# A graph network's second edge loop writes its sums every 1024 edges instead of every 512, and two operands move to PSUM

## The chip, the cores and the metric

One core of a Trainium2 chip runs the whole program. The metric is the device time of one execution in microseconds; the kernel before and the kernel after are run on the same chip, several times each.

## The reference

Two layers over a graph of 12,500 nodes and 212,500 edges, sorted by their target node `dst`. Each node has one edge to itself.

```
y = x @ weight[r]                    for 8 relations r
x1 = layernorm(x + segment_sum(y[type, dst], src) + bias)

a  = x1[src] @ W1a[:128] + edge_attr @ W1a[128:] + b1a      # 256 wide
h  = relu(group_norm(a));  h = relu(group_norm(h @ W1b + b1b))   # 128 wide, 8 groups
agg = segment_sum(h, dst) / count(dst)
out = layernorm(x1 + relu(group_norm([x1, agg] @ W2a + b2a)) @ W2b + b2b)
```

All of it is float32. A group norm subtracts the mean of each of 8 groups of a row (the kernel has centred the weights ahead, so no mean is subtracted in the loops) and multiplies by the reciprocal of the root of the mean square.

## The kernel before

Edges are worked on in quads: `QT` = 4 tiles of `P` = 128 edges, 512 edges a quad, `Q` = 416 quads. Four phases run one after the other.

`phase_tables` multiplies the nodes by the 8 relation weights into a table `y` in HBM, sorts the edges by source, and works out for every edge its number within a window of nodes: `src_rel` (by source, within `SPAN` = 256) for the first loop, `rel` (by target, within `WIDTH` = 64 of the first target of the quad) for the second. `step` says how many nodes the first target of a quad lies after that of the quad before. If all numbers fit, a flag `windowed` makes both loops take their windowed branch, and only that is described here.

`phase_edges0`, the first loop, is software-pipelined by `pipeline`: in step t each engine handles quads t minus a lag, and each engine writes out its own order with semaphores.
- GpSimd gathers 128 rows of `y` at a time, four gathers a quad, by an indirect DMA (L738); its slots (4 quads) come free when TensorE has used them.
- VectorE writes one-hot matrices: `picks` (L770, 128 x 4 x 256, `iota` compared with `src_rel`) for this loop, and `hot` (L774, 128 x 4 x 64, `iota` compared with `rel`; L776, 64 more columns that shift the window, `apart` compared with `step`) for the second loop. `iota`, `apart`, `src_rel`, `rel` and `step` lie in SBUF.
- TensorE multiplies edge attributes by `W1a` (L609) and `vals` by `picks` into a span of 256 nodes (L830).
- VectorE adds the span to the running sums `acc` in SBUF (L785), two instructions a quad.
- ScalarE copies the products of L609 out (L616) and writes the gathers' indices (L869).
- SP, the queue of plain DMAs, loads attributes (L598), stores the products of quad t-3 (L602) and `hot` of quad t-3 (L700). VectorE writes slot q mod 4 of `hot` after the store of quad q-4 has landed.
- Once in four steps a tile of 128 nodes that is complete is normalised and multiplied (L621 to L689; L639 is VectorE's sum of squares, L645 ScalarE's root).

`phase_edges1`, the second loop, is pipelined in the same way. A quad goes through: loads and gathers of `xa` (L1027, lag 1), the add (L1171, VectorE), squares (L1100, ScalarE), sums of squares (L1164, VectorE), root (L1117, ScalarE), reciprocal (L1178, VectorE, both norms of a step in one instruction), scaling (L1190, VectorE: `a` in SBUF times `rs` in SBUF), eight transposes (L1042, TensorE), relu (L1111, ScalarE), product with `W1b` (L1065 to L1068, TensorE), the second norm in the same way (L1135, L1158, L1104, L1178, L1184, L1050, L1123), back transposes (L1058, L1129), and the merge: `hot` transposed times `h` (L1082) plus the carried sums of the window before, shifted by the last 64 columns of `hot` (L1085), into one bank `psM`. ScalarE copies it to `window_sums` (L1143), and SP writes these 64 rows at the first target of the quad (L998), each write after the one before has landed. TensorE's order within a step is L1042, L1050, L1058, L1065 to L1068, L1082, L1085. VectorE's is L1158, L1164, L1171, L1178, L1184, L1190.

`phase_nodes2` reads the sums and works out the nodes' output in 28 pieces.

Of the kernel before, what the change touches and what calls it, by code (L numbers as in the profile page):

```python
# [53 lines left out]
WINDOW = QE  # L54
WIDTH = 64
HOT = (QT + 1) * WIDTH
# [480 lines left out]
def phase_edges0(nc, k):  # L537
# [5 lines left out]
    with ExitStack() as ctx:  # L543
# [5 lines left out]
        hot = sb("e0_hot", [P, DEEP, HOT], FP32)  # L549
# [16 lines left out]
        ps_xa = ctx.enter_context(nc.psum_tensor("e0_ps_xa", [P, 2, H], FP32))  # L566
        ps = ps_span[:].rearrange("p r (j c) -> p r j c", c=C)
# [13 lines left out]
        hot_ready, hot_stored = sem("e0_hot_ready"), [sem(f"e0_hot_stored{i}") for i in range(DEEP)]  # L581
# [109 lines left out]
        def sync_steps(sp, windowed):  # L691
            for slot, at in spans(sp, SAVE_A if windowed else STORE):
                if (q := at(0)) is not None:
                    load_attributes(sp, slot % RING, q)
                if (q := at(STORE)) is not None:
                    s = at_slot(slot, STORE, DEEP)
                    store_products(sp, s, q)
                    if windowed:
                        sp.wait_ge(hot_ready, (q + 1) * 2)
                        sp.dma_start(k.hot[bass.ds(q, 1)].rearrange("a p m -> (a p) m"), hot[:, s, :]).then_inc(hot_stored[s], 16)  # L700
                if windowed and (i := tile_at(slot, at, SAVE_X1)) is not None:
                    save_x1(sp, i)
                if windowed and (i := tile_at(slot, at, SAVE_A)) is not None:
                    save_node_products(sp, i)
            for slot in range(DEEP):
                sp.wait_ge(a_stored[slot], 16 * (Q // DEEP))
                if windowed:
                    sp.wait_ge(hot_stored[slot], 16 * (Q // DEEP))
# [55 lines left out]
        def vector_steps(dve, windowed):  # L764
            if windowed:
                for slot, at in spans(dve, SCALE):
                    if (q := at(0)) is not None:
                        if had(q, DEEP):
                            dve.wait_ge(spans_ready, q - (DEEP - 1))
                        nc.vector.tensor_tensor(picks[:, slot], k.iota[:].unsqueeze(1).broadcast_to((P, QT, SPAN)),  # L770
                                                spread(k.src_rel[:, bass.ds(q * QT, QT)], P, SPAN), ALU.is_equal).then_inc(picks_ready, 1)
                        if had(q, DEEP):
                            dve.wait_ge(hot_stored[slot], uses(q - DEEP, slot, 16, DEEP))
                        nc.vector.tensor_tensor(hot[:, slot, 0:QT * WIDTH].rearrange("p (j n) -> p j n", j=QT), k.iota[:, 0:WIDTH].unsqueeze(1).broadcast_to((P, QT, WIDTH)),  # L774
                                                spread(k.rel[:, bass.ds(q * QT, QT)], P, WIDTH), ALU.is_equal).then_inc(hot_ready, 1)
                        nc.vector.tensor_tensor(hot[:, slot, QT * WIDTH:HOT].unsqueeze(1), k.apart[:].unsqueeze(1), spread(k.step[:, bass.ds(q, 1)], P, WIDTH),  # L776
                                                ALU.is_equal).then_inc(hot_ready, 1)
# [152 lines left out]
def phase_edges1(nc, k):  # L930
# [3 lines left out]
    with ExitStack() as ctx:  # L934
# [15 lines left out]
        rs = sb("e1_rs", [P, RING, 2, QT * G], FP32)  # L950
        hot = sb("e1_hot", [P, DEEP, HOT], FP32)
# [10 lines left out]
        sd = pb("e1_sd", [P, RING, 2, BANK // (2 * RING)])[:, :, :, 0:QT * G]  # L962
        S = {n: sem(f"e1_{n}_ready") for n in ("a", "sq_a", "ss_a", "sd_a", "rs", "norm_a", "t", "hT", "b", "sq_b", "ss_b", "sd_b", "norm_b",
# [4 lines left out]
        hot_in = [sem(f"e1_hot_in{i}") for i in range(DEEP)]  # L968
# [6 lines left out]
        def sync_steps(sp, windowed):  # L975
            for slot, at in steps(sp, SCATTER):
# [9 lines left out]
                if (q := at(HOTS)) is not None and windowed:  # L986
                    s = at_slot(slot, HOTS, DEEP)
                    if had(q, DEEP):
                        sp.wait_ge(S["sum"], q - (DEEP - 1))
                    sp.dma_start(hot[:, s, :], k.hot[bass.ds(q, 1)].rearrange("a p m -> (a p) m")).then_inc(hot_in[s], 16)  # L990
                if (q := at(SCATTER)) is not None and windowed:
                    s = at_slot(slot, SCATTER)
                    sp.wait_ge(S["out"], q + 1)
                    sp.sem_inc(k.issued, 1)
                    if had(q, 1):
                        sp.wait_ge(added[0], q * 16)
                    first = sp.value_load(k.base_i[0:1, bass.ds(q, 1)], min_val=0, max_val=N)
# [6 lines left out]
            if windowed:  # L1004
                sp.wait_ge(added[0], 16 * Q)
# [27 lines left out]
        def tensor_steps(pe, windowed):  # L1033
            for slot, at in steps(pe, MERGE):
# [35 lines left out]
                if (q := at(MERGE)) is not None:  # L1070
                    s = at_slot(slot, MERGE)
                    pe.wait_ge(S["h"], q + 1)
                    if isinstance(q, int) and q == 0:
                        pe.wait_ge(S["ones"], 2)
                    if had(q, 1):
                        pe.wait_ge(S["out"], q)
                    if windowed:
                        of = at_slot(slot, MERGE, DEEP)
                        pe.wait_ge(hot_in[of], uses(q, of, 16, DEEP))
                        carried = had(q, 1)  # L1080
                        for j in range(QT):
                            last = nc.tensor.matmul(psM[0:WIDTH, 0:SW], hot[:, of, j * WIDTH:(j + 1) * WIDTH], h[:, s, j, :], start=j == 0,  # L1082
                                                    stop=j == QT - 1 and not carried)
                        if carried:
                            last = nc.tensor.matmul(psM[0:WIDTH, 0:SW], hot[:, of, QT * WIDTH:HOT], window_sums[:, 1 - s, :], start=False, stop=True)  # L1085
                    else:
                        pe.wait_ge(S["eq"], q + 1)
# [4 lines left out]
        def scalar_steps(act, windowed):  # L1092
            flat = lambda x: x.rearrange("p j c -> p (j c)")
            for slot, at in steps(act, MERGE):
# [41 lines left out]
                if (q := at(MERGE)) is not None:  # L1136
                    s = at_slot(slot, MERGE)
                    act.wait_ge(S["sum"], q + 1)
                    if had(q, RING):
                        for table in range(1 if windowed else K1):  # L1140
                            act.wait_ge(added[table], (q - 1) * (16 if windowed else 16 * QT // K1))
                    if windowed:
                        nc.scalar.copy(window_sums[0:WIDTH, s, :], psM[0:WIDTH, 0:SW]).then_inc(S["out"], 1)  # L1143
                    else:
                        nc.scalar.copy(merged[:, s, :, 0:C], psM[:].rearrange("p (j c) -> p j c", j=QT)).then_inc(S["out"], 1)

        def vector_steps(dve, windowed):
            groups = lambda x, n: x.rearrange("p (g k) -> p g k", g=n)
            nc.vector.memset(h[:, :, :, C:SW], 1.0).then_inc(S["ones"], 1)
            nc.vector.memset(window_sums[WIDTH:P], 0.0).then_inc(S["ones"], 1)  # L1150
            for slot, at in steps(dve, MERGE):
# [20 lines left out]
                if of_a is not None or of_b is not None:  # L1172
                    if of_a is not None:
                        dve.wait_ge(S["sd_a"], of_a + 1)
                    if of_b is not None:
                        dve.wait_ge(S["sd_b"], of_b + 1)
                    of = slice(0 if of_a is not None else 1, 2 if of_b is not None else 1)
                    nc.vector.reciprocal(rs[:, slot % RING, of, :], sd[:, slot % RING, of, :]).then_inc(S["rs"], 1)  # L1178
                    dve.wait_ge(S["rs"], of_a + 1 if of_a is not None else of_b + (GN_B - GN_A + 1))
                if (q := of_b) is not None:  # L1180
                    s = at_slot(slot, GN_B)
                    if had(q, RING):
                        dve.wait_ge(S["n"], q - 1)
                    nc.vector.tensor_tensor(groups(norm_b[:, s, :], QT * G), psB[:, s].rearrange("p j (g k) -> p (j g) k", g=G),  # L1184
                                            spread(rs[:, slot % RING, 1, :], P, C // G), ALU.mult).then_inc(S["norm_b"], 1)
                if (q := of_a) is not None:
                    s = at_slot(slot, GN_A)
                    if had(q, RING):
# [232 lines left out]
def build(nc, k):  # L1421
# [3 lines left out]
    k.hot = nc.dram_tensor("hot", (Q, P, HOT), FP32, kind="Internal").ap()  # L1425
# [81 lines left out]
```

## Time and profile before

| | |
|---|---|
| median of 3 runs | 5186.16 us (5183.62 to 5208.49) |
| the profiled execution | 5186.69 us, of which the span 5184.9 us |
| mean granted clock of TensorE | 0.955 of full speed |
| busy in the span | TensorE 4463.2 us (86%), VectorE 3737.2 us (72%), ScalarE 2766.9 us (53%), GpSimd 3700.8 us (71%) |
| DMA | 1157.35 MB, mean 223 GB/s |
| first loop's gathers | 340.7 us to 2637.5 us |
| second loop's gathers | 2682.9 us to 4950.4 us |

"Span" is the time from the first to the last instruction. A line of a view names the line of code, the engine, the operation, what it writes and reads, the number of instructions, their busy time and mean, and the idle time of the engine just before them with what ended it. "Issue" is idle time in which the engine waited for nothing that the profile shows. PE is TensorE, DVE VectorE, ACT ScalarE, POOL GpSimd, SPq the queue of SP.

### The profile page before, as it was taken

How to read it: one execution, taken by the hardware profiler on the slowest of the kernel's cores; microseconds unless marked ns; L12 is line 12 of the kernel's file. 1: busy time of each engine (PE TensorE's matmuls, PEld its weight loads, DVE VectorE, ACT ScalarE, POOL GpSimd, SP SyncE). 2: the span in 40 equal slices, each digit the busy share in tenths (PEclk: the TensorE clock that was granted, in tenths of full speed). 3: DMA queues.
4: the chain of work that ended last, by engine and by line, in shares of the span. 5: the costliest groups of instructions: out<-in, count | busy, mean ns of one | idle time of the engine just before them, and what ended most of it. 6: DMA issues, size and time to landing. Idle time of an engine off the chain costs nothing. (4 is left out here: it accounts for less than half of the span.)

```text
span 5184.9 us, 106510 instructions
## 1 busy us (share of the span) xinstructions
PE 4463.2 (86%) x26637; PEld 3620.0 (70%) x26637; DVE 3737.2 (72%) x5575; ACT 2766.9 (53%) x5406; POOL 3700.8 (71%) x3523
## 2 busy tenths in 40 slices
PE   6767777778877777877759999999999999999987
PEld 3345656556655566656638888888888888888866
DVE  8854444444444444444539999999999999999969
ACT  3322222222222222222228888888888888888855
POOL 4637777777777777777757777777777777777710
PEclk8889999999999999999979999999999999999999
DMA  5466777767777777777757777777777777777744
GB/s 215 163 224 221 222 230 232 237 222 239 239 230 231 238 229 243 235 232 231 244 180 218 230 231 230 228 227 230 230 230 228 228 230 230 230 229 227 230 149 157
DMA packets 597886, 1157.35 MB, mean 223 GB/s; under 512 B 162417, under 2 KB 335218, under 8 KB 597042
## 3 DMA queue, kind: packets, MB, share of 16 engines
q1 hardware_dynamic: 462114, 821.76, 48.0%
q0 software_dynamic: 134688, 328.18, 22.0%
q10 hardware_dynamic: 1008, 6.54, 0.3%
q8 instruction: 32, 0.52, 0.0%
q14 instruction: 44, 0.36, 0.0%
HBM read 759.57 MB, written 396.45 MB: 223 GB/s over the span
## 5 line engine op out<-in xcount | busy, mean ns | idle before, releaser
L738 POOL DMA_INDIRECT e_vals<-y_table,e_y_idx x1664 | 1789.9, 1076 | 521.4 <-issue 482.8
L1027 POOL DMA_INDIRECT e_xa<-xa_table,e_xa_idx x1664 | 1760.7, 1058 | 552.2 <-issue 494.4
L616 ACT COPY e_edge_a<-e_ps_a 128x1024 f32<-128x1024 f32 x416 | 421.0, 1012 | 1730.4 <-PE e_ps_a L609 1730.4
L830 PE MATMUL e_ps_span<-e_picks,e_vals 128*128 128x256 f32 x3328 | 899.1, 418 | 509.6 <-DMA e_vals<-y_table,e_y_idx 486.0
L830 PEld LDWEIGHTS e_ps_span<-e_picks,e_vals 128*128 128x128 f32 x3328 | 654.0, 204 | 718.1 <-issue 497.7
L785 DVE TENSOR_TENSOR acc<-e_ps_span,acc 128x256 f32 x832 | 353.6, 425 | 1070.1 <-PE e_ps_span L830 942.6
L609 PE MATMUL e_ps_a<-w1a_e,e_ea 128*128 128x256 f32 x3328 | 817.2, 390 | 15.5 <-DMA e_ea<-in_ea_T 15.5
L609 PEld LDWEIGHTS e_ps_a<-w1a_e,e_ea 128*128 128x128 f32 x3328 | 646.2, 199 | 147.8 <-issue 45.4
L1067 PE MATMUL e_psB<-w1b_c,e_hT 128*128 128x128 f32 x3328 | 688.1, 289 | 0.0
L1068 PE MATMUL e_psB<-w1b_c,e_hT 128*128 128x128 f32 x3328 | 645.4, 276 | 0.0
L1111 ACT ACTIVATE e_hT<-e_psT,gn1a 128x512 f32<-128x512 f32 x832 | 635.1, 763 | 3.6 <-PE e_psT L1042 3.3
L1067 PEld LDWEIGHTS e_psB<-w1b_c,e_hT 128*128 128x128 f32 x3328 | 504.7, 192 | 94.6 <-issue 94.6
L770 DVE TENSOR_TENSOR e_picks<-iota,src_rel 128x1024 f32<-128x1024 f32 x416 | 507.5, 1220 | 24.5 <-issue 24.4
L1171 DVE TENSOR_TENSOR e_a<-e_edge_a,e_xa 128x1024 f32<-128x1024 f32 x416 | 505.0, 1214 | 25.7 <-DMA e_xa<-xa_table,e_xa_idx 20.8
L1190 DVE TENSOR_TENSOR e_norm_a<-e_a,e_rs 128x1024 f32<-128x1024 f32 x416 | 518.1, 1245 | 0.1
L1068 PEld LDWEIGHTS e_psB<-w1b_c,e_hT 128*128 128x128 f32 x3328 | 507.1, 193 | 0.0
L1164 DVE TENSOR_REDUCE e_ss_a<-e_sq_a 128x32 f32<-128x1024 f32 x416 | 502.2, 1207 | 0.0
L1042 PE MATMUL e_psT<-eye,e_norm_a 128*128 128x128 f32 x3328 | 456.8, 281 | 42.8 <-DVE e_norm_a L1190 42.8
L1100 ACT ACTIVATE e_sq_a<-e_a 128x1024 f32<-128x1024 f32 x416 | 440.4, 1059 | 51.0 <-DVE e_a L1171 25.6
L1082 PE MATMUL e_psM<-e_h,e_hot 128*64 128x129 f32 x3328 | 457.9, 279 | 0.4 <-issue 0.4
L1042 PEld LDWEIGHTS e_psT<-eye,e_norm_a 128*128 128x128 f32 x3328 | 358.9, 141 | 116.7 <-issue 73.8
L1082 PEld LDWEIGHTS e_psM<-e_h,e_hot 128*64 128x64 f32 x3328 | 356.5, 136 | 50.5 <-issue 1.1
(208 smaller groups left out, 5787.6 us busy)
## 6 DMA issues: line engine op xcount, KB each, us to landing
edge_a<-e_edge_a SPq DMA_DIRECT2D x416, 512.0 KB
e_edge_a<-edge_a SPq DMA_DIRECT2D x416, 512.0 KB
e_ea<-in_ea_T SPq DMA_DIRECT2D x416, 256.0 KB, 3.0
hot<-e_hot SPq DMA_DIRECT2D x416, 160.0 KB
e_hot<-hot SPq DMA_DIRECT2D x416, 160.0 KB
y_table<-t_y SPq DMA_DIRECT2D x98, 512.0 KB, 2.8
e_vals<-y_table,e_y_idx POOLq DMA_INDIRECT x1664
e_xa<-xa_table,e_xa_idx POOLq DMA_INDIRECT x1664
```

The costliest lines, as they stand in the source:

```text
L609: last = nc.tensor.matmul(ps_a[:, j * H:(j + 1) * H], ea[:, slot, j * P:(j + 1) * P], k.w1a_e[:], start=True, stop=True)
L738: nc.gpsimd.indirect_dma_start(vals[:, slot, j, :], None, k.y.rearrange("n (r c) -> (n r) c", r=R), bass.IndirectOffsetOnAxis(ap=y_idx[:, ...
L770: nc.vector.tensor_tensor(picks[:, slot], k.iota[:].unsqueeze(1).broadcast_to((P, QT, SPAN)), spread(k.src_rel[:, bass.ds(q * QT, QT)], P, ...
L830: last = nc.tensor.matmul(ps_span[:, slot % RING, half * SPAN:(half + 1) * SPAN], vals[:, slot, j, :], picks[:, slot, j, :], start=j % PAI ...
L1027: nc.gpsimd.indirect_dma_start(xa[:, s, j, :], None, k.xa, bass.IndirectOffsetOnAxis(ap=xa_idx[:, s, j:j + 1], axis=0)).then_inc(gathered[ ...
L1042: last = nc.tensor.transpose(psT[:, half, j, :], norm_a[:, s, j * H + half * P:j * H + (half + 1) * P], k.eye[:])
L1067: nc.tensor.matmul(psB[:, s, j, :], hT[:, s, 0, j, :], k.w1b_c[:, 0, :], start=False, stop=False)
L1068: last = nc.tensor.matmul(psB[:, s, j, :], hT[:, s, 1, j, :], k.w1b_c[:, 1, :], start=False, stop=j == QT - 1)
L1082: last = nc.tensor.matmul(psM[0:WIDTH, 0:SW], hot[:, of, j * WIDTH:(j + 1) * WIDTH], h[:, s, j, :], start=j == 0, stop=j == QT - 1 and not ...
L1111: nc.scalar.activation(flat(hT[:, s, half]), flat(psT[:, half]), ACT.Relu, bias=k.gn1a[:, 1, half:half + 1], scale=k.gn1a[:, 0, half:half ...
L1171: nc.vector.tensor_tensor(a[:, s, :], edge_a[:, s, :], xa[:, s].rearrange("p j h -> p (j h)"), ALU.add).then_inc(S["a"], 1)
L1190: nc.vector.tensor_tensor(groups(norm_a[:, s, :], QT * G), groups(a[:, at_slot(slot, GN_A, DEEP), :], QT * G), spread(rs[:, slot % RING, 0 ...
```

## The change

- The window of the second layer's sums becomes two quads, 1024 edges (`QUADS` = 2, 208 windows), and 80 nodes wide. `hot` of a window holds 8 one-hot matrices of 80 columns and one of 80 for the shift: 720 columns, 360 KB, where one of a quad was 320 columns, 160 KB. In both loops its ring has 2 slots of a window instead of 4 of a quad. In the first loop SP stores it at every second step, the step in which VectorE wants the slot again. In the second loop TensorE sums two quads in `psM` before the carried sums are added, and ScalarE copies and SP writes once for two quads. The carry reads 80 rows, so `window_sums` is no longer zeroed below.
- In the first loop `iota` and `apart` are copied to a PSUM bank once, and L770, L774 and L776 read them there.
- In the second loop the roots move from PSUM to SBUF, the reciprocals of the two norms are two instructions, the first norm's are written to PSUM (`rs_a`) and read there by L1190, the second norm's to SBUF (`rs_b`).

```diff
-WINDOW = QE
-WIDTH = 64
-HOT = (QT + 1) * WIDTH
+QUADS = 2
+WINDOW = QUADS * QE
+WIDTH = 80
+HOT = (QUADS * QT + 1) * WIDTH
@@ first loop, SP
-                    if windowed:
-                        sp.wait_ge(hot_ready, (q + 1) * 2)
-                        sp.dma_start(k.hot[bass.ds(q, 1)].rearrange("a p m -> (a p) m"), hot[:, s, :]).then_inc(hot_stored[s], 16)
+                    if windowed and s % QUADS == QUADS - 1:
+                        r, s = at(STORE, QUADS), s // QUADS
+                        sp.wait_ge(hot_ready, (r + 1) * (QUADS + 1))
+                        sp.dma_start(k.hot[bass.ds(r, 1)].rearrange("a p m -> (a p) m"), hot[:, s, :]).then_inc(hot_stored[s], 16)
@@ first loop, VectorE
+                nc.vector.tensor_copy(ps_iota[:, 0:SPAN], k.iota[:]).then_inc(iota_ready, 1)
+                nc.vector.tensor_copy(ps_iota[:, SPAN:SPAN + WIDTH], k.apart[:]).then_inc(iota_ready, 1)
+                dve.wait_ge(iota_ready, 2)
...
-                        nc.vector.tensor_tensor(picks[:, slot], k.iota[:].unsqueeze(1).broadcast_to((P, QT, SPAN)),
+                        nc.vector.tensor_tensor(picks[:, slot], ps_iota[:, 0:SPAN].unsqueeze(1).broadcast_to((P, QT, SPAN)),
                                                 spread(k.src_rel[:, bass.ds(q * QT, QT)], P, SPAN), ALU.is_equal).then_inc(picks_ready, 1)
-                        if had(q, DEEP):
-                            dve.wait_ge(hot_stored[slot], uses(q - DEEP, slot, 16, DEEP))
-                        nc.vector.tensor_tensor(hot[:, slot, 0:QT * WIDTH].rearrange("p (j n) -> p j n", j=QT), k.iota[:, 0:WIDTH].unsqueeze(1).broadcast_to((P, QT, WIDTH)),
+                        r, s, half = at(0, QUADS), slot // QUADS, slot % QUADS
+                        if had(r, RING) and half == 0:
+                            dve.wait_ge(hot_stored[s], uses(r - RING, s, 16))
+                        nc.vector.tensor_tensor(hot[:, s, half * QT * WIDTH:(half + 1) * QT * WIDTH].rearrange("p (j n) -> p j n", j=QT),
+                                                ps_iota[:, 0:WIDTH].unsqueeze(1).broadcast_to((P, QT, WIDTH)),
                                                 spread(k.rel[:, bass.ds(q * QT, QT)], P, WIDTH), ALU.is_equal).then_inc(hot_ready, 1)
...
+                        if half == QUADS - 1:
+                            nc.vector.tensor_tensor(hot[:, s, QUADS * QT * WIDTH:HOT].unsqueeze(1), ps_iota[:, SPAN:SPAN + WIDTH].unsqueeze(1),
+                                                    spread(k.step[:, bass.ds(r, 1)], P, WIDTH), ALU.is_equal).then_inc(hot_ready, 1)
@@ second loop, SP
+                if s % QUADS == 0 and (r := at(HOTS, QUADS)) is not None and windowed:
+                    s = s // QUADS
+                    if had(r, RING):
+                        sp.wait_ge(S["sum"], (r - 1) * QUADS)
+                    sp.dma_start(hot[:, s, :], k.hot[bass.ds(r, 1)].rearrange("a p m -> (a p) m")).then_inc(hot_in[s], 16)
@@ second loop, TensorE's merge
-                        carried = had(q, 1)
+                        carried = had(r, 1) and half == QUADS - 1
                         for j in range(QT):
...
                         if carried:
-                            last = nc.tensor.matmul(psM[0:WIDTH, 0:SW], hot[:, of, QT * WIDTH:HOT], window_sums[:, 1 - s, :], start=False, stop=True)
+                            last = nc.tensor.matmul(psM[0:WIDTH, 0:SW], hot[0:WIDTH, of, QUADS * QT * WIDTH:HOT], window_sums[0:WIDTH, 1 - of, :], start=False, stop=True)
@@ second loop, ScalarE
-                    act.wait_ge(S["rs"], q + (GN_B - GN_A - 1))
+                    if had(q, RING):
+                        act.wait_ge(S["rs_b"], q - 1)
...
+                    if windowed and of % QUADS == QUADS - 1:
+                        act.wait_ge(S["sum"], q + 1)
...
+                        nc.scalar.copy(window_sums[0:WIDTH, of // QUADS, :], psM[0:WIDTH, 0:SW]).then_inc(S["out"], 1)
@@ second loop, VectorE
-                    nc.vector.reciprocal(rs[:, slot % RING, of, :], sd[:, slot % RING, of, :]).then_inc(S["rs"], 1)
...
+                    dve.wait_ge(S["sd_b"], q + 1)
+                    nc.vector.reciprocal(rs_b[:, s, :], sd[:, slot % RING, 1, :]).then_inc(S["rs_b"], 1)
...
+                    dve.wait_ge(S["sd_a"], q + 1)
+                    nc.vector.reciprocal(rs_a[:, s, :], sd[:, slot % RING, 0, :]).then_inc(S["rs"], 1)
...
-                                            spread(rs[:, slot % RING, 0, :], P, H // G), ALU.mult).then_inc(S["norm_a"], 1)
+                                            spread(rs_a[:, s, :], P, H // G), ALU.mult).then_inc(S["norm_a"], 1)
```

## Rows read from the trace of the kernel before

**Rows 1.** The page of the whole span, first line.

```profile
span 5184.9 us, 106510 instructions
```

**Rows 2.** Engines' busy time by stretch: stretch, length, PE, PEld, DVE, ACT, POOL, clock, DMA share, GB/s.

```profile
1000.00:2637.00 1637.00, 1286.58 (x5186) 988.99 (x5187) 789.46 (x1702) 417.50 (x963) 1275.26 (x1187) 0.95 0.73 235
...
2827.00:4950.00 2123.00, 2123.00 (x16764) 1856.37 (x16765) 2059.06 (x2340) 1834.87 (x3508) 1647.81 (x1560) 1.00 0.76 229
```

**Rows 3.** Groups by line, and the gather's own line with min/median/max ns.

```profile
L738 POOL DMA_INDIRECT e_vals<-y_table,e_y_idx x1664 | 1789.9, 1076 | 521.4 <-issue 482.8 <-ACT e_y_idx L869 26.3 <-PE e_ps_span L830 12.2
L830 PE MATMUL e_ps_span<-e_picks,e_vals 128*128 128x256 f32 x3328 | 899.1, 418 | 509.6 <-DMA e_vals<-y_table,e_y_idx 486.0 <-DVE e_picks L770 20.1 <-DVE acc L785 3.0
L785 DVE TENSOR_TENSOR acc<-e_ps_span,acc 128x256 f32 x832 | 353.6, 425 | 1070.1 <-PE e_ps_span L830 942.6 <-issue 69.6 <-DVE acc L785 0.5
L774 DVE TENSOR_TENSOR e_hot<-iota,rel 128x256 f32<-128x256 f32 x416 | 175.9, 423 | 112.8 <-DMA hot<-e_hot 111.7
...
L738 POOL DMA_INDIRECT e_vals<-y_table,e_y_idx x1664: 947/952/2002, 340.7 to 2636.6; - x185
```

**Rows 4.** Timeline: the first and the last of the 383 long gathers under L770 or L774.

```profile
356.33 1.22 DVE L770 TENSOR_TENSOR e_picks<-iota,src_rel 128x1024 f32<-128x1024 f32 x1
357.20 1.18 POOL L738 DMA_INDIRECT e_vals<-y_table,e_y_idx  x1 [0.30 <-issue]
...
2627.95 1.22 DVE L770 TENSOR_TENSOR e_picks<-iota,src_rel 128x1024 f32<-128x1024 f32 x1
2628.28 1.72 POOL L738 DMA_INDIRECT e_vals<-y_table,e_y_idx  x1 [0.30 <-issue]
```

**Rows 5.** Timelines of DVE and of POOL in the second loop.

```profile
3503.11 0.69 DVE L1184 TENSOR_TENSOR e_norm_b<-e_psB,e_rs 128x512 f32<-128x512 f32 x1
...
3506.78 1.21 DVE L1171 TENSOR_TENSOR e_a<-e_edge_a,e_xa 128x1024 f32<-128x1024 f32 x1
...
3503.59 0.95 POOL L1027 DMA_INDIRECT e_xa<-xa_table,e_xa_idx  x1 [0.30 <-issue]
...
3507.36 1.47 POOL L1027 DMA_INDIRECT e_xa<-xa_table,e_xa_idx  x1 [0.30 <-issue]
```

**Rows 6.** Timeline of PE in the second loop: the end of one quad and the next.

```profile
3504.23 1.10 PE L1082 MATMUL e_psM<-e_h,e_hot 128*64 128x129 f32 x8
3505.17 0.38 PE L1085 MATMUL e_psM<-e_window_sums,e_hot 128*64 128x129 f32 x2
3505.48 1.09 PE L1042 MATMUL e_psT<-eye,e_norm_a 128*128 128x128 f32 x8
...
3510.93 1.09 PE L1042 MATMUL e_psT<-eye,e_norm_a 128*128 128x128 f32 x8
```

**Rows 7.** Timeline of DVE in the second loop.

```profile
3514.20 0.69 DVE L1184 TENSOR_TENSOR e_norm_b<-e_psB,e_rs 128x512 f32<-128x512 f32 x1
3514.81 1.28 DVE L1190 TENSOR_TENSOR e_norm_a<-e_a,e_rs 128x1024 f32<-128x1024 f32 x1
...
3518.87 0.55 DVE L1178 RECIPROCAL e_rs<-e_sd 128x64 f32<-128x64 f32 x1
3519.45 0.69 DVE L1184 TENSOR_TENSOR e_norm_b<-e_psB,e_rs 128x512 f32<-128x512 f32 x1
```

**Rows 8.** Timelines of SP's queue, DVE and PE in the first loop, around quad 212.

```profile
1507.64 0.33 SPq L700 DMA_DIRECT2D hot<-e_hot  x1
...
1511.28 0.33 SPq L700 DMA_DIRECT2D hot<-e_hot  x1
...
1511.54 0.42 DVE L774 TENSOR_TENSOR e_hot<-iota,rel 128x256 f32<-128x256 f32 x1 [0.92 <-DMA hot<-e_hot]
...
1514.39 0.99 DVE L785 TENSOR_TENSOR acc<-e_ps_span,acc 128x256 f32 x2 [2.29 <-PE e_ps_span L830]
...
1523.83 0.48 PE L830 MATMUL e_ps_span<-e_picks,e_vals 128*128 128x256 f32 x1 [3.48 <-DMA e_vals<-y_table,e_y_idx]
```

**Rows 9.** Groups by line with shapes kept apart, last phase.

```profile
L1401 DVE RECIPROCAL n_rs<-n_sd 128x32 f32<-128x32 f32 x14 | 4.8, 343 | 0.0
```

More of the change, by code:

```diff
@@ L706, in sync_steps @@
                 sp.wait_ge(a_stored[slot], 16 * (Q // DEEP))
-                if windowed:
-                    sp.wait_ge(hot_stored[slot], 16 * (Q // DEEP))
+                if windowed and slot < RING:
+                    sp.wait_ge(hot_stored[slot], 16 * (W // RING))
             if not windowed:
@@ L967, in phase_edges1 @@
         gathered = [sem(f"e1_gathered{i}") for i in range(DEEP)]
-        hot_in = [sem(f"e1_hot_in{i}") for i in range(DEEP)]
+        hot_in = [sem(f"e1_hot_in{i}") for i in range(RING)]
         keys_in = [sem(f"e1_keys_in{i}") for i in range(RING)]
@@ L985, in sync_steps @@
                     sp.dma_start(edge_a[:, s, :], k.edge_a[bass.ds(q, 1)].rearrange("a p m -> (a p) m")).then_inc(edge_a_in[s], 16)
[L986 to L993, printed above, removed]
+                s = at_slot(slot, HOTS, DEEP)
+                if s % QUADS == 0 and (r := at(HOTS, QUADS)) is not None and windowed:
[3 more added lines that the diff above has]
+                    sp.dma_start(hot[:, s, :], k.hot[bass.ds(r, 1)].rearrange("a p m -> (a p) m")).then_inc(hot_in[s], 16)
+                s = at_slot(slot, SCATTER, DEEP)
+                if s % QUADS == QUADS - 1 and (r := at(SCATTER, QUADS)) is not None and windowed:
+                    s = s // QUADS
+                    sp.wait_ge(S["out"], r + 1)
                     sp.sem_inc(k.issued, 1)
-                    if had(q, 1):
-                        sp.wait_ge(added[0], q * 16)
-                    first = sp.value_load(k.base_i[0:1, bass.ds(q, 1)], min_val=0, max_val=N)
+                    if had(r, 1):
+                        sp.wait_ge(added[0], r * 16)
+                    first = sp.value_load(k.base_i[0:1, bass.ds(r, 1)], min_val=0, max_val=N)
                     sp.dma_start(k.sums1[0][bass.ds(first, WIDTH), :], window_sums[0:WIDTH, s, :]).then_inc(added[0], 16)
@@ L1137, in scalar_steps @@
                     s = at_slot(slot, MERGE)
[L1138 to L1144, printed above, removed]
+                    r, of = at(MERGE, QUADS), at_slot(slot, MERGE, DEEP)
+                    if windowed and of % QUADS == QUADS - 1:
+                        act.wait_ge(S["sum"], q + 1)
+                        if had(r, RING):
+                            act.wait_ge(added[0], (r - 1) * 16)
+                        nc.scalar.copy(window_sums[0:WIDTH, of // QUADS, :], psM[0:WIDTH, 0:SW]).then_inc(S["out"], 1)
+                    if not windowed:
+                        act.wait_ge(S["sum"], q + 1)
+                        if had(q, RING):
+                            for table in range(K1):
+                                act.wait_ge(added[table], (q - 1) * (16 * QT // K1))
                         nc.scalar.copy(merged[:, s, :, 0:C], psM[:].rearrange("p (j c) -> p j c", j=QT)).then_inc(S["out"], 1)
```

56 lines of the change are left out of this document (30 added, 26 removed).

## The prediction

> **What bounds the kernel now.** I read the span first [rows 1], then the stretches [rows 2], the groups by line [rows 3], and then the timelines of the two edge loops, which together hold nine tenths of the span. The reader is to see in each stretch which engine never waits for another.
>
> First loop (about 341 to 2638 us, 416 quads, 2297 us, so 5.52 us a quad). GpSimd's gathers set the pace. The 1664 gathers of L738 are busy 1789.9 us and the 521.4 us of idle before them is almost all "issue" (482.8 us) [rows 3]: no data holds GpSimd up. TensorE at L830 sat idle 486.0 us for the gathered rows [rows 3]; it is busy 1286.6 of 1637 us [rows 2], or 4.34 us a quad. But the gather is not of one length: its median is 952 ns and its longest 2002 ns [rows 3]. The excess over the median is 1789.9 - 1664 x 0.952 = 205.8 us. The timeline says when it comes: in 383 of the 384 gathers that took over 1.0 us, a VectorE comparison of L770 or L774 was running when the gather began. The first began at 357.20 while L770 ran until 356.33 + 1.22 = 357.55; 357.20 + 1.18 - 0.95 = 357.43. The last began at 2628.28, and 2628.28 + 1.72 - 0.95 = 2629.05, against an end of L770 at 2629.17 [rows 4]. So the gather does its 0.95 us of work only from about 0.1 us before the end of the comparison.
>
> Which VectorE work does that? L770 and L774 read two tensors in SBUF (iota and a table of numbers), and so does L1171 in the second loop: the gather that began at 3507.36 under it took 1.47 us. The gather at 3503.59 began while L1184 ran (3503.11 to 3503.80), whose first input is in PSUM, and took 0.95 us [rows 5]. Over the whole second loop none of the 185 gathers that began under L1184 was longer than 1.0 us, and none of the 276 in the first loop that began under L785 (PSUM and SBUF).
>
> Second loop (2827 to 4950 us at its even pace). TensorE is busy 2123.0 of 2123 us, clock 1.00 [rows 2]. Busy alone proves little, as ends are modelled, but its starts do: L1042 starts a quad at 3505.48 and the next at 3510.93 [rows 6], 5.45 us, and the 16764 matmuls of the stretch, 43 a quad, give 389.9 quads of 5.445 us. TensorE waits for no engine there. GpSimd doesn't set the pace: its bare work is 4 x (0.952 + 0.305) = 5.03 us, and it is held in step by L1171. VectorE is close behind: from L1184 at 3514.20 to L1184 at 3519.45 it went round in 5.25 us [rows 7].
>
> **The change part by part.**
>
> 1. Comparisons of the first loop read iota from PSUM. L770, L774 and L776 then have one input in SBUF and one in PSUM, as L785 has. The excess goes: the pace becomes 4 x (0.952 + 0.305) = 5.03 us (0.305 is (2297 - 1790) / 1664), 416 x 5.03 = 2092 us instead of 2297: -205 us. The comparison itself costs the same: I take 423 ns for L774 [rows 3], of 256 elements from SBUF, against 425 ns for L785, 256 elements with one input in PSUM. Bounds: 0 (the gathers still wait) and -206 us (all excess gone). I take -200, leaving 5 us for the start and the end of the loop. What is next in line at 5.03 us? TensorE needs 4.34, VectorE 789.5 / 1637 x 5.52 = 2.7 and ScalarE 1.4. The sixteen DMA engines are busy 0.73 of the time at 235 GB/s [rows 2]. At 5.03 us a quad and 20 KB more for hot, that is 0.73 x 5.52 / 5.03, about 0.80 and 260 GB/s. No row shows such a rate; 0.76 is the highest here. If they stopped at 0.76, the quad would take 5.3 us and the gain be some 90 us.
>
> The Trainium skill ("SBUF — State Buffer", Who interferes with whom) says that a VectorE instruction with two SBUF inputs contends with a GpSimd instruction that reads SBUF, and one with at most one SBUF input does not; the trace agrees [rows 4, 5]. The same section supposes that tensor_tensor does not hold up descriptor generation, since that needs the write interface. By that the loop would keep its 5.52 us and part 1 give nothing. The 205.8 us of excess speak against it.
>
> 2. hot is stored every other quad, and its ring holds two windows. Before, VectorE at step t reused a slot whose store SP had issued at step t-1: issued at 1507.64, the store let L774 start at 1511.54 [rows 8], so it lands in 3.9 us. L774 waited 111.7 us for it in all [rows 3], for nothing, as VectorE then waits for TensorE at L785 anyway. Now at even steps it waits for the store that SP issues in the same step, such as the one at 1511.28 [rows 8], and it is 360 KB, not 160. The store queues behind 768 KB of attributes and products; if the time goes by the bytes of all three (1128 for 928 KB) it lands in 4.7 us, and L774 starts at 1516.0 where it was ready at 1510.6. Queued behind it on VectorE is L785 (at 1514.39 before, then some 2 us later), and then the node's L639, for which ScalarE's root waits. TensorE wants that L785 only for the spans of quad 212, at 1523.83 [rows 8], some 1.5 us earlier at the new pace, so 5 us remain. Cost 0; without that cover all that is late falls on every second quad. The upper bound is in rival D.
>
> 3. The copies into PSUM at the loop's head: two instructions under 0.5 us. L774 gets 64 columns more a quad, one L776 in two goes. All of it lies in VectorE's slack of some 2.3 us a quad.
>
> 4. The carry of the second loop (L1085) goes from every quad to every second. L1085 starts at 3505.17 and the next group at 3505.48 [rows 6]: 0.31 us on TensorE, which sets the pace, halved: -0.155 us a quad. Weights of 80 columns for 64 cost nothing: eight transposes with weights of 128 columns (L1042) take 1.09 us, eight of L1082 with 64 take 1.10 [rows 6]. New pace 5.29 us, 416 x 0.155 = -65 us. Bounds: 0 and -65.
>
> 5. VectorE in the second loop: one reciprocal of 64 becomes two of 32. The 64 took 0.55 us, and L1184, which waits for its result, started 0.58 us after it [rows 7]. One of 32 is the first form of L1401, 343 ns [rows 9]. Two that don't wait for each other overlap by 0.08 us, as L1184 (0.69 us long) does with L1190 started 0.61 us later [rows 7], so I take 2 x 0.26, some 0.53 us. Bounds: -0.05 and, without overlap, 0.69 - 0.58 = +0.11 us. The second of them waits for L1117 later than the joint one did, and the gathers lose the 24 us that L1190 costs them, for which nothing waits. VectorE's round stays at 5.2 to 5.3 us against 5.29: it comes close to setting the pace. I take 5 us off for that: -60 us.
>
> 6. ScalarE's copy of the sums (L1143) is made half as often, on an engine with idle time. SP's loads of hot for the second loop now wait for the merge of the step before, but the load is wanted two quads later: covered by over 10 us. SP's writes of sums halve. Nothing on the path.
>
> The phases before, between and after the loops keep their time. Sum against the profiled execution: 5186.7 (span 5184.9 and 1.8 around it) - 200 - 60 = 4926.7. That execution is 0.5 us above the median of 5186.2, so I forecast 4926.
>
> **Rivals.**
>
> A. DMA engines or the latency of their transfers hold the first loop at about 5.3 us a quad: 5186 - 90 - 60 = 5036. For: 0.80 has not been seen here. Against: TensorE has 1.2 us a quad of slack, the gathers 4 slots. 12%.
>
> B. VectorE or the chain TensorE, ScalarE, VectorE takes the second loop over and it stays at about 5.42 us: 5186 - 200 - 10 = 4976. For: VectorE's slack is 0.25 us now and under 0.1 then. Against: its undisturbed round is 5.25. 10%.
>
> C. The change doesn't do what it is built for: the gathers still wait, because the stretch comes from any long VectorE instruction, or a PSUM operand in place of the first input doesn't end it: 5186 - 60 = 5126. Against: L785 and L1184 [rows 5]. 3%. The supposition in the Trainium skill's page "SBUF — State Buffer" leads to the same time.
>
> D. Slower: the store of hot. The chain that it would make runs over four quads: two quads of TensorE's work (2 x 4.34), 1.4 us from the end of L609 to the issue of the store, its landing L, then L774 and L785 (1.4 us), after which TensorE can go on: 11.5 + L. It binds from L = 4 x 5.03 - 11.5 = 8.6 us. The kernel is slower than before from four quads of 22.1 + 0.6 us (0.6 being what part 4 gives back), L = 11.2. If landing grew with hot's size alone it would be 3.9 x 360 / 160 = 8.8 us, the edge; at 13 us the quad is 6.1 us and the time 5186 + 240 - 60 = 5366. Against: most of the 3.9 us is the 768 KB ahead. 3%.
>
> That the window of 80 isn't wide enough, so that the slow branches run, would cost thousands of us; the keys are 17 to a node, so 1024 edges span some 60 nodes. Under 1%.
>
> **How the numbers follow.** The likeliest case, both gains, has 71%: 4926, its own range 4900 to 4955. The range for 8 in 10 takes in B: 4900 to 4990. A, C, D and the window, 19 in 100, lie outside. A measurement here tells 0.5% (26 us) from no change. Faster takes the likeliest, A, B and most of C: 0.94 (with the other 2 in 100 of C, where part 4 fails too, as no change: 0.02); slower takes D and the window that doesn't fit: 0.04.
>
> **What would show it.** Part 1: mean of the gather in the first loop falls from 1.076 to about 0.95 us, its longest under 1.1, the loop's end from 2638 to about 2435 us. Part 2: L774 waits for the store of hot in nearly every second step, and L785 is later, with TensorE's wait still put down to the gathers. Part 4: TensorE's steps alternate between 5.45 and 5.13 us, 5.29 in the mean. Part 5: VectorE's share stays about 97%. The forecast is wrong if gathers in the first loop wait for ScalarE or TensorE instead (A, D), or if TensorE in the second loop shows waits for L1190 or L1111 (B).

## Result and the profile after

The kernel after takes 4857 us in the median of three executions (4846 to 4871; before 5187 in the median of four), ratio 0.936 with the interval 0.932 to 0.940. A fourth execution, at a granted clock of 0.83 where the others had 0.97 to 0.98, took 5075 us and is left out of these numbers. In a later comparison on another chip the kernel took 4856 us (before 5191), 0.936 (0.934 to 0.938). The forecast was 4926, range 4900 to 4990: right in direction, but the gain was some 70 us larger, and the time lies below the range.

The profiled execution (4846 us) by stretches of even pace, in the columns of [rows 2]:

```profile
span 4844.4 us, 101283 instructions
...
1000.00:2300.00 1300.00, 1076.85 (x4525) 807.01 (x4523) 686.54 (x1357) 367.61 (x838) 983.15 (x1035) 1.00 0.79 262
2620.00:4600.00 1980.00, 1978.59 (x16190) 1788.37 (x16187) 1963.32 (x2698) 1779.91 (x3278) 1510.11 (x1542) 1.00 0.81 244
```

The first loop's gathers with their shortest, median and longest ns, then groups of the whole execution (busy us, mean ns | idle ahead, and what ended it):

```profile
L742 POOL DMA_INDIRECT e_vals<-y_table,e_y_idx x1664: 947/952/1100, 340.3 to 2432.8; - x185
```

```profile
L1040 POOL DMA_INDIRECT e_xa<-xa_table,e_xa_idx x1664 | 1631.6, 981 | 550.1 <-issue 474.3 <-DMA e_xa_idx<-in_src_quads 75.8
...
L840 PE MATMUL e_ps_span<-e_picks,e_vals 128*128 128x256 f32 x3328 | 839.2, 396 | 361.4 <-DMA e_vals<-y_table,e_y_idx 329.6 <-DVE acc L795 17.3 <-DVE e_picks L777 13.3
L782 DVE TENSOR_TENSOR e_hot<-e_ps_iota,rel 128x320 f32<-128x320 f32 x416 | 202.2, 486 | 545.6 <-DMA hot<-e_hot 545.6
```

First loop: the last gather starts at 2432.8 where it started at 2636.6 [rows 3], 204 us earlier from the same start. The longest of the 1664 gathers took 1100 ns, not 2002. That is 5.03 us a quad, as forecast. The sixteen DMA engines did 262 GB/s at 0.79 busy, as the sum said they would have to. VectorE waited 545.6 us for the store of hot, where it had waited 111.7 [rows 3]. That is five times as much, and it cost nothing: the idle time ahead of the gathers is 525.3 us, 521.4 before. TensorE still waits above all for the gathers.

Second loop: from the first gather to the last it took 4614.5 - 2476.9 = 2137.6 us, against 4949.5 - 2682.9 = 2266.6 before. 129 us, where 60 were forecast. The profiled execution is 80 us below its forecast of 4926.7, and 69 of them are here. The first loop gave 3 to 4 more than the 200 forecast, and the stretches between and behind the loops, which the forecast left alone, gave 8. A quad now has 42 TensorE records (41, and 2 for the carry of every second): 16190 / 42 = 385.5 quads in 1980 us, 5.136 us each, against 5.445 before and 5.29 forecast. The timeline of TensorE, to be held against [rows 6]:

```profile
3502.61 0.39 PE L1081 MATMUL e_psB<-w1b_c,e_hT 128*128 128x128 f32 x2
3502.83 1.05 PE L1098 MATMUL e_psM<-e_h,e_hot 128*80 128x129 f32 x8
3503.72 0.39 PE L1101 MATMUL e_psM<-e_window_sums,e_hot 80*80 80x129 f32 x2
...
3513.14 1.05 PE L1098 MATMUL e_psM<-e_h,e_hot 128*80 128x129 f32 x8
3514.03 0.39 PE L1101 MATMUL e_psM<-e_window_sums,e_hot 80*80 80x129 f32 x2
3514.25 1.04 PE L1055 MATMUL e_psT<-eye,e_norm_a 128*128 128x128 f32 x8
```

Look at the starts, not the durations. From L1081's last to L1098 is 0.22 us. The same step in the kernel before goes from the second of these rows to the one of L1082 at 3504.23 in [rows 6], with weights of 64 columns:

```profile
3503.69 0.39 PE L1067 MATMUL e_psB<-w1b_c,e_hT 128*128 128x128 f32 x2
3503.91 0.39 PE L1068 MATMUL e_psB<-w1b_c,e_hT 128*128 128x128 f32 x2
```

0.32 us, against 0.22 us between these two products of one shape. Then 0.89 us from the merge's start to the carry where it was 0.94, and 0.22 us from the carry to the transposes where it was 0.31. Over a thousand microseconds of either kernel the means go from 0.317 to 0.223, from 0.939 to 0.887 and from 0.313 to 0.252.

A row of several matmuls is a group. From the last matmul of a group to the first of the next, the step into the merge falls from 0.205 to 0.112 us. From L1082's last to L1085's first, both with weights of 64 columns, the kernel before has 0.109 us: it isn't the 64 columns that cost, but the change of them. The 0.05 us within the eight of the merge is its first step, 0.161 us against 0.110. The step from start to start into the merge is 0.22 us in both halves of a window, one with three waits ahead of it and one with a single wait, so it isn't the number of waits.

### The profile page after: what moved, and what is told of

The parts are those of the page before. It is cut to its first block and busy times, and to the rows that moved or that the text cites. A ratio compares the mean times of both kernels' runs of the same rounds, so it can differ in the third digit from the quotient of the medians.

```text
span 4844.4 us, 101283 instructions
## 1 busy us (share of the span) xinstructions
PE 4256.2 (88%) x26221; PEld 3484.1 (72%) x26221; DVE 3651.7 (75%) x5781; ACT 2735.8 (56%) x5198; POOL 3364.4 (69%) x3523
## 5 line engine op out<-in xcount | busy, mean ns | idle before, releaser
L1040 POOL DMA_INDIRECT e_xa<-xa_table,e_xa_idx x1664 | 1631.6, 981 | 550.1 <-issue 474.3
L742 POOL DMA_INDIRECT e_vals<-y_table,e_y_idx x1664 | 1582.7, 951 | 525.3 <-issue 461.7
L840 PE MATMUL e_ps_span<-e_picks,e_vals 128*128 128x256 f32 x3328 | 839.2, 396 | 361.4 <-DMA e_vals<-y_table,e_y_idx 329.6
L840 PEld LDWEIGHTS e_ps_span<-e_picks,e_vals 128*128 128x128 f32 x3328 | 608.9, 192 | 583.2 <-issue 374.5
L612 PE MATMUL e_ps_a<-w1a_e,e_ea 128*128 128x256 f32 x3328 | 792.8, 381 | 15.5 <-DMA e_ea<-in_ea_T 15.5
L612 PEld LDWEIGHTS e_ps_a<-w1a_e,e_ea 128*128 128x128 f32 x3328 | 623.4, 192 | 140.2 <-issue 43.9
L1081 PE MATMUL e_psB<-w1b_c,e_hT 128*128 128x128 f32 x3328 | 643.9, 275 | 0.0
L782 DVE TENSOR_TENSOR e_hot<-e_ps_iota,rel 128x320 f32<-128x320 f32 x416 | 202.2, 486 | 545.6 <-DMA hot<-e_hot 545.6
L777 DVE TENSOR_TENSOR e_picks<-e_ps_iota,src_rel 128x1024 f32<-128x1024 f32 x416 | 506.3, 1217 | 7.6
L1081 PEld LDWEIGHTS e_psB<-w1b_c,e_hT 128*128 128x128 f32 x3328 | 505.8, 192 | 0.0
L1214 DVE TENSOR_TENSOR e_norm_a<-e_a,e_rs_a 128x1024 f32<-128x1024 f32 x416 | 502.4, 1208 | 0.1
L1098 PE MATMUL e_psM<-e_h,e_hot 128*80 128x129 f32 x3328 | 436.4, 273 | 0.0
```

What stands on the lines that cost most here:

```text
L612: last = nc.tensor.matmul(ps_a[:, j * H:(j + 1) * H], ea[:, slot, j * P:(j + 1) * P], k.w1a_e[:], start=True, stop=True)
L742: nc.gpsimd.indirect_dma_start(vals[:, slot, j, :], None, k.y.rearrange("n (r c) -> (n r) c", r=R), bass.IndirectOffsetOnAxis(ap=y_idx[:, ...
L777: nc.vector.tensor_tensor(picks[:, slot], ps_iota[:, 0:SPAN].unsqueeze(1).broadcast_to((P, QT, SPAN)), spread(k.src_rel[:, bass.ds(q * QT, ...
L840: last = nc.tensor.matmul(ps_span[:, slot % RING, half * SPAN:(half + 1) * SPAN], vals[:, slot, j, :], picks[:, slot, j, :], start=j % PAI ...
L1040: nc.gpsimd.indirect_dma_start(xa[:, s, j, :], None, k.xa, bass.IndirectOffsetOnAxis(ap=xa_idx[:, s, j:j + 1], axis=0)).then_inc(gathered[ ...
L1081: last = nc.tensor.matmul(psB[:, s, j, :], hT[:, s, 1, j, :], k.w1b_c[:, 1, :], start=False, stop=j == QT - 1)
```

## Experiments

Theory T: TensorE pays about 0.09 us each time it goes from weights of 128 columns to weights of 64, and again on the way back. The window of 80 nodes freed it of that. By T the width, which the forecast priced at nothing, holds a good half of what the second loop gained. Rival Q: the borders are TensorE's queue working off its waits, which the change made fewer. Rival V: VectorE's joint reciprocal set the pace before.

The pace is that of 3000 to 4500 us of the one profiled execution: TensorE's records, by 43 or 42 a quad (e10's by its gathers, as some of TensorE's records are missing there). The medians come from three chips, on which the kernel before took 5191, 5192 and 5193 us; ratios are to the same chip. Each interval reaches 8 to 15 us to either side.

| kernel | median, us | ratio to before | us a quad, second loop |
|---|---|---|---|
| before | 5191 | 1 | 5.445 |
| after (e9) | 4856 | 0.936 (0.934 to 0.938) | 5.13 |
| e1: before, width 80 | 5160 | 0.993 (0.992 to 0.995) | 5.41 |
| e3: after, merge over 64 columns | 4935 | 0.951 (0.949 to 0.953) | 5.34 |
| e4: after, joint reciprocal | 4907 | 0.946 (0.944 to 0.947) | 5.31 |
| e5: after, bias over 128 rows | 4823 | 0.929 (0.928 to 0.931) | 5.06 |
| e10: e5 again, beside e9 | 4818 | 0.929 (0.927 to 0.931) | 5.06 |
| e7: after, first norm's reciprocals in SBUF | 5358 | 1.031 (1.029 to 1.034) | 6.40 |
| e8: before, width 80, split reciprocals | 5117 | 0.985 (0.982 to 0.988) | 5.25 |
| e2: before, iota in PSUM | 4980 | 0.959 (0.956 to 0.961) | 5.446 |
| e6: after, iota in SBUF | 5027 | 0.968 (0.965 to 0.970) | 5.13 |
| e12: e7 with a spare reciprocal | 4899 | 0.944 (0.942 to 0.946) | 5.24 |

**e3, the width put back.**

```diff
-psM[0:WIDTH, 0:SW], hot[:, of, t * WIDTH:(t + 1) * WIDTH]
+psM[0:64, 0:SW], hot[:, of, t * WIDTH:t * WIDTH + 64]
```

(the carry and ScalarE's copy in the same way)

> The kernel after, with merge and carry working on 64 of the 80 columns only; the sums of nodes 64 and up of a window are left out. T: the step into the merge is 0.31 us again, and the step out of it; TensorE needs 0.2 us a quad more, 5.29 to 5.32 us a quad where it is 5.135, 65 to 75 us more than the kernel after, about 4920 us. Q and V: as the kernel after, about 4855 us.

4935 us, 78 more than the kernel after. The three steps were back at 0.317, 0.937 and 0.316 us, though the waits were those of the kernel after. Both rivals expected no change here, so neither accounts for the 78 us; T does.

**e1, the width alone.**

```diff
-WIDTH = 64
+WIDTH = 80
```

> The kernel before with one thing changed: windows of a quad stay, but are 80 nodes wide, so the merge's weights have 80 columns and not 64. Theory T (TensorE pays about 0.09 us each time it goes from weights of 128 columns to weights of 64 and back, and the width of 80 frees it of that): the step into L1082 falls from 0.317 to 0.22 us, L1082's eight from 0.94 to 0.89, L1085's from 0.31 to about 0.23; TensorE could go at 5.22 us a quad and VectorE's round of about 5.25 sets the pace, 416 x 0.2 = 80 us less in the second loop, about 5105 us in all. Rival Q (those borders are TensorE's queue working off its waits, which the change halved): nothing changes but 32 KB more of hot a quad, 5187 us. Rival V (VectorE's joint reciprocal set the pace before): 5187 us.

The steps on TensorE fell as T says: 0.224 and 0.887 us. The time did not: 5160 us, 31 less than before where T expected 80, and the runs scatter from 5144 to 5187. The profiled execution is the slowest of the six, 5187 us, so its 5.41 us a quad isn't that of the median. TensorE had been freed and something else was in the way. In this trace the add L1171 waits for its gathers (waits of VectorE from 3000 to 4500 us: total us, times, longest):

```profile
DVE e_a L1171 <- issue: 14.4, 26, 1.1
DVE e_a L1171 <- DMA e_xa<-xa_table,e_xa_idx: 11.7, 21, 0.9
```

In the kernel before, that wait is not there at the even pace. The two make 0.09 us a quad, on top of VectorE's own round of some 5.25. A second loss lies in the first loop: with `hot` of 320 columns and iota still in SBUF it took 14 us longer (gathers from 337.8 to 2647.5 us; their mean 1084 ns, not 1076). e8 and e4 look at the second loop.

**e8, width 80 with the kernel after's reciprocals**, the window still one quad.

> The kernel before with windows of one quad, 80 nodes wide, and the two reciprocals of the kernel after (first norm's in PSUM); the first loop reads iota in SBUF as before. TensorE could go at 5.24 us a quad, VectorE at 5.05, no gather is stretched by L1190: the second loop goes at 5.24 us instead of 5.445, 85 us less than the kernel before, about 5105 us, and steadier than the width alone (5144 to 5187 us). If the joint reciprocal or the gathers had nothing to do with the scatter of the width alone: again 5160 us.

5117 us and 5.25 us a quad, with no wait of the add. It is 12 us above the expected time, and the first loop is 14 us longer here too. So width and split reciprocals together are worth 5.445 - 5.25 = 0.195 us a quad, 81 us, and the carry of every second quad, the rest to 5.13, 0.12 us or 50 us. The forecast had 0.155 us for the carry and 0 for the other.

**e4, one reciprocal for both norms** in the kernel after, roots in PSUM, reciprocals in SBUF.

```diff
-nc.vector.reciprocal(rs_b[:, s, :], sd[:, slot % RING, 1, :])
-nc.vector.reciprocal(rs_a[:, s, :], sd[:, slot % RING, 0, :])
+nc.vector.reciprocal(rs[:, slot % RING, of, :], sd[:, slot % RING, of, :])
```

> The kernel after, with the reciprocals of both norms in one instruction again, roots in PSUM and reciprocals in SBUF. V: the whole excess over the forecast goes, the second loop is at 5.29 us a quad or above, 65 us more than the kernel after, about 4920 us. T: TensorE could still go at 5.10 us, but VectorE's round is 5.2 to 5.25 and sets the pace, 30 to 50 us more, about 4890 to 4905 us; the steps into and out of the merge on TensorE stay short (0.22 us). Q: as T.

4907 us, 51 more, and 5.31 us a quad. The time lies between T's 4905 and V's 4920 and the pace is V's 5.29 or above, so this run doesn't part the two; e3 did. The step into the merge stays short, 0.223 us, and VectorE's round is 5.24 us, as in the rows below: with the joint reciprocal VectorE sets the pace (with 0.06 us a quad in which the add waits), and the split is needed to use what the width frees.

```profile
3506.00 1.21 DVE L1191 TENSOR_TENSOR e_a<-e_edge_a,e_xa 128x1024 f32<-128x1024 f32 x1
3507.13 0.55 DVE L1198 RECIPROCAL e_rs<-e_sd 128x64 f32<-128x64 f32 x1
3507.71 0.69 DVE L1204 TENSOR_TENSOR e_norm_b<-e_psB,e_rs 128x512 f32<-128x512 f32 x1
3508.32 1.28 DVE L1210 TENSOR_TENSOR e_norm_a<-e_a,e_rs 128x1024 f32<-128x1024 f32 x1
...
3511.24 1.21 DVE L1191 TENSOR_TENSOR e_a<-e_edge_a,e_xa 128x1024 f32<-128x1024 f32 x1
```

```profile
3508.34 0.95 POOL L1039 DMA_INDIRECT e_xa<-xa_table,e_xa_idx  x1 [0.30 <-DMA e_xa_idx<-in_src_quads]
```

**e7, one of the two things that e4 undid**: the reciprocals stay split, the first norm's go to SBUF.

```diff
-rs_a = pb("e1_rs_a", [P, RING, BANK // RING])[:, :, 0:QT * G]
+rs_a = sb("e1_rs_a", [P, RING, QT * G], FP32)
```

> The kernel after, with the first norm's reciprocals in SBUF; the two reciprocals stay two instructions. It splits the 50 us that the joint reciprocal cost. Theory G (with TensorE freed, the gathers that begin under L1214, which then reads two tensors in SBUF, are stretched again, GpSimd's four take over 5.2 us and the add L1193 waits for them at times): 25 to 50 us more than the kernel after, 4880 to 4905 us, gathers of the second loop 1.00 to 1.03 us in the mean, some waits of L1193. Theory V (the joint reciprocal costs by its length and the wait for its own result on VectorE): as the kernel after, 4850 to 4865 us.

5358 us: 500 us more than the kernel after, and slower than the kernel before. Neither theory had this. Timelines of VectorE and GpSimd:

```profile
3505.77 1.23 DVE L1193 TENSOR_TENSOR e_a<-e_edge_a,e_xa 128x1024 f32<-128x1024 f32 x1 [1.62 <-DMA e_xa<-xa_table,e_xa_idx]
3506.92 0.35 DVE L1197 RECIPROCAL e_rs_b<-e_sd 128x32 f32<-128x32 f32 x1
3507.18 0.29 DVE L1201 RECIPROCAL e_rs_a<-e_sd 128x32 f32<-128x32 f32 x1
3507.39 0.63 DVE L1207 TENSOR_TENSOR e_norm_b<-e_psB,e_rs_b 128x512 f32<-128x512 f32 x1
3507.93 1.21 DVE L1214 TENSOR_TENSOR e_norm_a<-e_a,e_rs_a 128x1024 f32<-128x1024 f32 x1
```

```profile
3506.07 1.75 POOL L1040 DMA_INDIRECT e_xa<-xa_table,e_xa_idx  x1 [0.30 <-issue]
3508.13 1.84 POOL L1040 DMA_INDIRECT e_xa<-xa_table,e_xa_idx  x1 [0.30 <-issue]
```

The gather of 3506.07 was held by the add until 3507.00 - 0.13 = 6.87 and ended at 3507.82. The next one began at 3508.13 and found L1214 running since 3507.93, with two inputs in SBUF again: 1.84 us. Held twice in nearly every quad, 0.5 us in the mean under the add (0.8 here) and 0.88 under L1214, the four gathers need 6.4 us, and now the add waits 1.26 us a quad for them, and TensorE for the add. The held gather sets the clock for the next: after its release 0.13 us before the end of the add, the next begins 0.95 + 0.30 us later, 1.13 us after the add's end. In e7 L1214 starts 0.93 us after the add's end and is there first: all of the 413 gathers that began under it were held. In the kernel before the scaling started 1.25 us after the add's end in the mean, but in half of the quads 1.11, as in nearly all of e4. By the recorded starts that is 0.02 us ahead of the gather, not behind it. In the rows of e4 above L1210 starts at 3508.32 and the gather at 3508.34, while L1204 runs to 3508.40, and the gather isn't held. Of the 402 gathers of e4 that began 0.01 to 0.03 us after L1210's start none was, and the few that came later were. So the kernel before got by with some hundredths of a microsecond.

**e12, extra work.** If this is so, more work on VectorE between the two must help.

```diff
+nc.vector.reciprocal(spare[:, s, :], sd[:, slot % RING, 0, :])
 nc.vector.reciprocal(rs_a[:, s, :], sd[:, slot % RING, 0, :])
```

> The kernel of e7_rs_a_sbuf with one more reciprocal of 32 on VectorE between the two, written to a tile that nothing reads: pure extra work of 0.2 to 0.27 us a quad. Theory P (what costs e7 its 500 us is that L1214 starts 0.93 us after the end of the add, just ahead of the second gather, which comes 1.13 us after it; with 1.25 us, as in the kernel before, the gather gets in first): L1214 starts 1.15 to 1.2 us after the add, the gathers' mean falls from 1.29 to about 1.02 us, VectorE's round of 5.3 us sets the pace, about 4930 us, 420 us less than e7. Theory N (two SBUF inputs under L1214 cost in any position, as often as chance has it): as e7, 5358 us or more.

4899 us: one useless instruction a quad, and 459 us less. Theory P; N falls.

```profile
3505.94 1.21 DVE L1194 TENSOR_TENSOR e_a<-e_edge_a,e_xa 128x1024 f32<-128x1024 f32 x1
3507.07 0.34 DVE L1198 RECIPROCAL e_rs_b<-e_sd 128x32 f32<-128x32 f32 x1
3507.33 0.29 DVE L1202 RECIPROCAL e_spare<-e_sd 128x32 f32<-128x32 f32 x1
3507.54 0.29 DVE L1203 RECIPROCAL e_rs_a<-e_sd 128x32 f32<-128x32 f32 x1
3507.75 0.62 DVE L1209 TENSOR_TENSOR e_norm_b<-e_psB,e_rs_b 128x512 f32<-128x512 f32 x1
3508.30 1.24 DVE L1216 TENSOR_TENSOR e_norm_a<-e_a,e_rs_a 128x1024 f32<-128x1024 f32 x1
```

```profile
3506.81 1.17 POOL L1041 DMA_INDIRECT e_xa<-xa_table,e_xa_idx  x1 [0.31 <-issue]
3508.28 0.95 POOL L1041 DMA_INDIRECT e_xa<-xa_table,e_xa_idx  x1 [0.30 <-issue]
3509.54 0.95 POOL L1041 DMA_INDIRECT e_xa<-xa_table,e_xa_idx  x1 [0.30 <-issue]
```

L1216 starts 1.15 us after the end of the add, at 3508.30; the gather began at 3508.28 and took 0.95 us. In the whole loop 4 gathers were held by L1216, where 413 were in e7. VectorE, busy 1500 of 1500 us, sets the pace at 5.24 us.

**e2 and e6, the first loop.**

```diff
-picks[:, slot], k.iota[:].unsqueeze(1)
+picks[:, slot], ps_iota[:, 0:SPAN].unsqueeze(1)
```

> The kernel before with only iota and apart copied to PSUM and read there in the first loop. The first loop goes at 5.03 us a quad instead of 5.52, its gathers take 0.95 us each, 200 us less: 4985 us. If a PSUM operand needed the smaller number of hot stores too (DMA engines): 5050 us or more.

> The kernel after with iota and apart read from SBUF again. The gathers of the first loop are stretched under L777 and L782 as before: 5.5 us a quad, 200 us more than the kernel after, about 5055 us; if the double-length store of hot, for which VectorE waits 545 us, costs something once the loop isn't held by the gathers alone, more than that.

e2: 4980 us, 213 less than the kernel before (5193 on that chip), gathers of 951 ns. e6: 5027 us, some 170 more than the kernel after and not 200; its gathers are 1062 ns, not the 1076 of before, and no run shows why (one comparison in two quads is gone, and the store of hot moves VectorE's work about). The long waits for that store, 724.7 us in all, cost nothing here either: the idle time ahead of the gathers is 523.8 us, against 521.4 in the kernel before. The PSUM operand alone makes the first loop's gain.

**e5 and e10, the same border elsewhere.** The bias product has weights of 3 rows; padded with zeros to 128:

```diff
-k.ones3[:], k.b1b_rows[:].rearrange
+k.ones_all[:], k.b1b_rows[:].rearrange
```

> The kernel after, with the bias product (L1078, weights of 3 rows) padded with zeros to 128 rows. If a change of the weights' rows costs as a change of their columns does (T, extended): the step from L1071 into L1078 falls from 0.53 to about 0.44 us and that out of L1078 from 0.31 to 0.22; TensorE could go at 4.92 us, VectorE's round of 5.05 sets the pace, 0.08 us a quad or 25 to 35 us less, about 4825 us. Q: nothing, 4855 us.

> The kernel of e5_bias128, unchanged, on the same chip as the kernel after: 4815 to 4830 us, 35 us less than e9_after.

4823 and 4818 us; the second is 39 less than the kernel after on the same chip (4856). It is the fastest version. The step into the product fell from 0.53 to 0.44 us and the one out of it from 0.31 to 0.22. The kernel after, then e5:

```profile
3505.37 0.60 PE L1071 MATMUL e_psH<-eye,e_hbT 128*128 128x128 f32 x4
3505.90 0.38 PE L1078 MATMUL e_psB<-b1b_rows,ones 3*128 3x512 bf16 x1
3506.21 0.49 PE L1080 MATMUL e_psB<-w1b_c,e_hT 128*128 128x128 f32 x2
```

```profile
3502.35 0.60 PE L1075 MATMUL e_psH<-eye,e_hbT 128*128 128x128 f32 x4
3502.79 0.38 PE L1082 MATMUL e_psB<-b1b_rows,ones_all 128*128 128x512 bf16 x1
3503.01 0.39 PE L1084 MATMUL e_psB<-w1b_c,e_hT 128*128 128x128 f32 x2
```

TensorE now waits for L1218 (the first norm, L1214 in the kernel after) before its transposes: 88.8 us in all, and VectorE is busy 1499.1 of 1500 us. The kernel after itself, beside it:

> The kernel after, unchanged, beside the other two of this job: 4850 to 4870 us.

## Why the prediction was wrong

Part 1 was right in mechanism and size: 204 us where the sum had 205 and the forecast took 200, and e2 shows it alone. Rival A, the DMA engines, didn't come about at 262 GB/s. Part 2 was right that the store costs nothing and that it lands 4.7 us after its issue (4.66 in the median, from the issue to L782's start). But VectorE waited 2.7 us for it at every second step, not the 5.4 us of the sum (1516.0 - 1510.6). Part 3 was right. Rivals C and D fell.

Part 4 failed, in the sentence "Weights of 80 columns for 64 cost nothing: eight transposes with weights of 128 columns (L1042) take 1.09 us, eight of L1082 with 64 take 1.10". The row compares two groups from within. What a width costs stands for the most part at the groups' borders, and the number was in the trace: 0.32 us from 3503.91 to 3504.23 against the 0.22 us between products of one shape. The term was bounded by 0 and -65 us. It was the carry alone, and the width's own gain, which with the split reciprocals makes 81 us of the second loop's 129 (e8), wasn't in it. The carry, priced at 65 us, gave about 50.

The Trainium skill's page "TensorEngine Tiling (Array Packing)", Tiling Modes, says that changing the tiling mode drains TensorE, and lists modes of 64 columns and of 32 rows. The 0.09 us at each change in e3 and e5 agree with that, if weights of 64 columns or of 3 rows count as such a mode; this kernel asks for no tiling, and no run here tests it.

Part 5 had two sizes wrong. VectorE's round was put at 5.2 to 5.3 us against 5.29, with 5 us off for it. It turned out at 5.05 (e5's 5.06 us a quad is VectorE's). The two reciprocals take 0.26 + 0.21 us from start to start, as L1207 doesn't wait for the one just before it, where the joint one took 0.58 to 0.59 (the sum had 0.53 for the two). And the scaling lost a stretch of its own: L1190 took 1.28 us in [rows 7], L1214 takes 1.21. With a round of 5.2 to 5.3 the second loop would have stayed near e4's 5.31, so the width's gain needed this one as well. Then "the gathers lose the 24 us that L1190 costs them, for which nothing waits" priced the PSUM operand by what its absence cost in the old order. In the new order its absence costs 500 us (e7). The operand changed from a saving of nothing to a cover, and the split, in the same change, is what brought the need for it: it took 0.17 us off the time between the add and the scaling (1.11 to 0.94 us in e7), where the gathers had some hundredths to spare. Had the change split the reciprocals and left the first norm's in SBUF, the forecast would still have been 4926, against 5358 measured. That the operand was moved as well is luck as far as the prediction goes.

What stays open: e8 changes width and reciprocals at once, so how much of its 81 us is each is known only roughly. e1 gives 31 us for the width without the split, after 14 lost in the first loop; e3 gives 78 us for it with the split in place. And why a change of width costs 0.09 us, no run shows.

## What to carry to other kernels

Where an engine sets the pace, price a change of shape at the borders between groups, start to start, not within a group. Where three engines stand within 8% of each other, as here at 5.45, 5.25 and 5.03 us a quad, a term that is nothing today may be the next bound; ask of each what it costs once the first is freed. Where two engines with periodic work contend, one's release sets the other's next start, and how much it costs hangs on which of two starts comes first: taking out an instruction of 0.2 us a quad (from e12 to e7) lost over 1.1 us a quad.

## What the runs showed of the hardware

- An indirect gather on GpSimd whose start falls under a VectorE instruction with two inputs in SBUF does its 0.95 us of work only from 0.12 to 0.13 us before that instruction's end, whatever its own start (383 of the 384 long gathers of the first loop before began under one, and all 413 under L1214 in e7 were held). A start up to 0.03 us after the recorded start of that instruction, while the one ahead of it still runs, isn't held (402 gathers in e4). With either input in PSUM (iota as first, rs_a as second) the gather isn't held: none of 396 under L777 and none of 412 under L1214 of the kernel after was longer than 1.0 us.
- A change between weights of 128 and of 64 columns costs TensorE 0.09 us each way at full clock (e3), and one between 128 and 3 rows 0.09 to 0.10 us (e5). Between 128 and 80 columns the step in is 0.112 us, as between products of one shape.
- VectorE instructions that don't wait for each other start 0.08 us before the end of the one ahead (0.35 us long, 0.26 us apart).
